# Moving 24 score matmuls of block 1 into the q, k, v stage, with k's weights loaded first and 18 weight chunks in block 6

## The chip, the cores and the metric

One Trainium2 chip, all eight cores, one batch element of the input on each; the cores don't talk to each other. The metric is the device time of the slowest core in microseconds (us). Of the kernel before three executions were timed: median 1710.99 us (1710.78 to 1711.27).

## The reference, cut to what matters

For each of 8 batch elements, x is 4096 x 1024, fp32:

```
q, k, v = x @ w_q, x @ w_k, x @ w_v                # 1024 -> 128
A = softmax(q @ k.T / sqrt(128))                   # 4096 x 4096
x = layernorm(x + (A @ v * mask) @ w_o)            # 128 -> 1024
g = silu(bitlinear(x, w_gate)) * bitlinear(x, w_up)
x = layernorm(x + bitlinear(g, w_down))            # 1024 -> 4096 -> 1024
```

`bitlinear` rounds its activations to 8 bits per token, and its weights to -1, 0 or 1 times the mean of their absolute values. That mean needs a whole pass over a matrix before the first weight can be rounded, so every weight is read twice (first pass: absolute sums, second pass: rounding), except for 16 chunks that are kept.

## The kernel before, in words

**q, k, v stage** (`for sb in range(NQB)` in `pe_program`, L1054 on). x comes transposed in eight blocks of 512 tokens, 2 MB each, into four buffers `xts`. GpSimd's queue issues them (L467, L472): the weights of q, k and v in one transfer of 1.5 MB, then block 0 in four parts, then blocks 1 to 3; block sb from 4 on waits until the v matmuls of block sb-4 are done. In stage sb TensorE does 8 matmuls for k (L1066), turns the previous v (`v_turn`), does 8 for q (L1074), two score matmuls, 8 for v (L1084), and two more score matmuls. ScalarE copies k, q and v out of PSUM.

**Maxima.** The softmax's offset of a query is its greatest score, so every score is computed twice: once for the maximum, once for the exponential. A score matmul for a maximum (`score_slot`, L1021: 128 queries by 512 keys) writes one of **two** PSUM banks `ps_m`, used in turn; VectorE reduces it (`score_max`, L578) into a column of `mpar`. `slot()` on TensorE makes matmul number n wait until the reduction of number n-2 is done. A query block of 512 needs 32 of them. `block_max` folds them, TensorE turns the result (`turn_max`, L1030), and VectorE writes the offset row (`neg_row`, L590). The 32 of block 0 run in the q, k, v stage, four in each; those of block b+1 run during block b of the attention, spread by `MX_AT` over its 16 steps (2 or 3 each, none in the last two). Block 7 has none.

**Attention.** Eight query blocks b of 16 steps j, two key tiles of 128 a step. A step has four matmuls for scores (L1125, and L1127, which subtracts the offset), one `score_slot` behind each pair, and then `attend` of the step before (L1102, L1108: four matmuls). ScalarE takes the exponential of 128x1024 scores a step (L986). Beside that, a planner (`ATT_TWO`) gives each step one or two of the 192 weight chunks (128x1024, 0.5 MB): first pass by ScalarE and VectorE in turn (L928, L610), second pass by GpSimd (L503, L509) and then ScalarE or VectorE (L937, L601). Chunks 0 to 63 and 128 to 159 are first passes, 64 to 127 and 160 to 191 second ones. A step may not have chunks for two steps behind each complete sum (`SUM_AT`, `SC_AT`). Before, `ATT_TWO` gives 23 chunks to each of blocks 4, 5 and 6 and 19 to block 7, 169 in all (`N_LAST`).

**FFN.** The other 23 chunks are spread over the first 20 of the 8 x 32 FFN steps (`FFN_CH`), and from `N_LAST` on they are rounded by ScalarE alone. Each step is 8 matmuls for gate (L1211) and 8 for up (L1218). SyncE's queue issues all weight loads in order (`w_load`, L330), each behind the wait for the chunk that had its slot, with the loads of x (L312), the row sums (L387) and the transposing DMA of the FFN's input (`turn_x`, L338) between them. w_o is its first transfer (L297); the first weight chunk waits for x's block 6.

Of the kernel before, what the change touches and what calls it, by code (L numbers as in the profile page):

```python
# [14 lines left out]
P = 128  # L15
# [5 lines left out]
NQB = 8  # L21
# [28 lines left out]
NRG = 3  # L50
QSRC = (4, 5, 1, 0, 2, 6, 3)

N_LAST = 169


CH = []
# [45 lines left out]


ATT_TWO = [(1, 4, 7, 10, 13)] * 3 + [(4, 7, 10, 13)]
ATT_TWO += [(1, 3, 5, 7, 9, 11, 13)] * 3 + [range(6)]
ATT_CH = {}
SUM_AT, SC_AT = [], []
_n, _wait = 0, 0
# [39 lines left out]
for _i in range(NCH):  # L148
# [15 lines left out]
    if _i not in MOVED:  # L164
# [2 lines left out]
    _last[_s] = _i  # L167


MX_AT = [2, 2, 3, 2, 2, 3, 2, 2, 3, 2, 2, 3, 2, 2, 0, 0]  # L170

SEMS = ["idn", "cst", "zr", "ldw", "ldo", "ldm", 
        "pq", "pk", "pv", "pvt", "eq", "ek", "ev", "evt",
        "mx", "mxr", "mcol", "mrow", "rsc", "ss", "pexp", "av", "hev", "wob",
        "wav", "waa", "wacc", "wsc", "wy", "wz", "wq", "wqv", "vst",
# [14 lines left out]
def build_program():  # L190
    nc = bass.Bass("TRN2", target_bir_lowering=False)
    xT = nc.dram_tensor("xT", [NQB, P, NHC, 512], F32R, kind="ExternalInput").ap()
    x = nc.dram_tensor("x", [S, D], F32, kind="ExternalInput").ap()
    w_qkv = nc.dram_tensor("w_qkv", [P, NHC, 3 * DH], F32R, kind="ExternalInput").ap()
    w_o = nc.dram_tensor("w_o", [DH, D], F32, kind="ExternalInput").ap()
    mask = nc.dram_tensor("mask", [DH, 1], I32, kind="ExternalInput").ap()
    wgT = nc.dram_tensor("wgT", [D, FF], F32, kind="ExternalInput").ap()
# [8 lines left out]
    def at(name, kb, shape, dt):  # L206
        return nc.alloc_sbuf_tensor_at(name, shape, dt, offset=BASE + int(kb * KB))
# [16 lines left out]
    keep = [at("keep%d" % i, 4 * i, [P, 1024], F32) for i in range(16)]  # L224
    junk = at("junk", 188, [P, 2, 1024], F32)
    wof = at("wof", 184, [P, D], F32)
    wqkv = at("wqkv", 188, [P, NHC, 3 * DH], F32R)
    vt = at("vt", 200, [P, 512], F32R)
    rsrow = at("rsrow", 202, [1, 512], F32)

# [26 lines left out]
    onesf = small("onesf", [P, P], F32, 512)  # L257
    ones_r = small("ones_r", [P, P], F32R, 512)
    wpar = small("wpar", [P, 96], F32, 384)
    mpar = small("mpar", [P, 8, 4], F32, 128)  # L260
    rinv = small("rinv", [P, NT], F32, 128)
    mcol = small("mcol", [P, 4], F32R, 16)
    maskf = small("maskf", [P, 1], F32, 4)
# [30 lines left out]


    def sp_program(sy):
        sy.dma_start(out=wof[:], in_=w_o).then_inc(sm["ldo"], 16)  # L297

        def x_load(t):
            if t >= NT:  # L300
                return
# [88 lines left out]


        sy.wait_ge(sm["ldx2"], 32)
        n_ld = 0
        for b in range(NQB):
            for j in range(16):
# [69 lines left out]
    def pool_program(gp):  # L465
        def xt_load(sb):
            gp.dma_start(out=xts[:, sb % NXT, :, :], in_=xT[sb]  # L467
                         ).then_inc(sm["ldx%d" % (sb % NXT)], 16)

        gp.dma_start(out=wqkv[:], in_=w_qkv).then_inc(sm["ldw"], 16)  # L470
        for a in range(4):
            gp.dma_start(out=xts[:, 0, 2 * a:2 * a + 2, :], in_=xT[0, :, 2 * a:2 * a + 2, :]  # L472
                         ).then_inc(sm["lx%d" % a], 16)
        for sb in range(1, NXT):
            xt_load(sb)
        gp.memset(identf[:], 0.0).then_inc(sm["idn"], 1)
        gp.wait_ge(sm["idn"], 1)
        gp.affine_select(out=identf[:], in_=identf[:],
                         compare_op=ALU.not_equal, fill=1.0, base=0,
                         pattern=[[-1, P]], channel_multiplier=1  # L480
                         ).then_inc(sm["idn"], 1)
        gp.memset(mhalf[:], -0.5).then_inc(sm["idn"], 1)
        gp.dma_start(out=maskf[:], in_=mask).then_inc(sm["ldm"], 16)
        pows = [0]

        def rstd(k):

            vep, rst = (vep1, rst1) if k[0] == 1 else (vep2, rst2)
            pows[0] += 1
            gp.wait_ge(sm["ve"], pows[0])  # L490
            gp.tensor_tensor(rst[:], vep[:], mhalf[:], ALU.pow).then_inc(sm["pw"], 1)  # L491

        def w_shift(i):

            _, w, r, c = CH[i]
            src = wst[SLOT[i]]
            if i in MOVED:
                src = keep[i - MOVED[0]]
                sem, n = FREE[PREV[i]]
                gp.wait_ge(sm[sem], n)  # L500
            else:
                gp.wait_ge(sm["wl%d" % SLOT[i]], 16 * USE[i])
            gp.tensor_scalar(wst[SLOT[i]][:], src[:], wscal[:, w:w + 1], MAGIC,  # L503
                             ALU.mult, ALU.add).then_inc(sm["wy"], 1)
            n_y[0] += 1
            if not ON_ACT[i]:

                gp.wait_ge(sm["wy"], n_y[0])
                gp.tensor_scalar(wst[SLOT[i]][:], wst[SLOT[i]][:], MAGIC + 1.0,  # L509
                                 MAGIC - 1.0, ALU.min, ALU.max).then_inc(sm["wz"], 1)  # L510

        n_y = [0]
        for sb in range(NXT, NQB):
            gp.wait_ge(sm["pv"], sb - NXT + 1)
            xt_load(sb)
        gp.wait_ge(sm["idn"], 3)
        gp.wait_ge(sm["wsc"], 1)
        for b in range(NQB):
            for j in range(16):
                for i in ATT_CH[(b, j)]:  # L520
                    if i == ND1:
                        gp.wait_ge(sm["wsc"], 2)
                    if CH[i][0] == 2:
                        w_shift(i)
                if b == NQB - 1 and j == 9:
                    rstd((1, 0))
        for t in range(3):
            for ob in range(NOB):
                if ob == 1:
                    rstd((1, t + 1))  # L530
                for i in FFN_CH.get(t * NOB + ob, []):
                    w_shift(i)
        for t in range(3, NT):
            if t < LAG + 1 + NPL:
                rstd((2, t - LAG - 1))
            elif t % 2 == 0:
                rstd((2, t - 4))
            if t + 1 < NT:
                rstd((1, t + 1))
            if t >= NPL + 4 and t % 2 == 0:  # L540
                rstd((2, t - 3))
        for t in range(NT - 4, NT):
            rstd((2, t))


    def dve_program(v):
# [26 lines left out]
            v.tensor_scalar(mrow[:, z // 4, (z % 4) * P:(z % 4 + 1) * P], onesf[:], 0.0,  # L573
                            None, ALU.mult).then_inc(sm["zr"], 1)

        def score_max(c, q):
            b = slot()
            v.tensor_reduce(mpar[:, c, q:q + 1], ps_m[:, b, :], AX.X, ALU.max  # L578
                            ).then_inc(sm["mxr"], 1)

        def block_max():

            v.wait_ge(sm["mxr"], n_mx[0])
            v.tensor_reduce(mcol[:], mpar[:].rearrange("p c q -> p q c"), AX.X, ALU.max
                            ).then_inc(sm["mcol"], 1)

        def neg_row(b):
# [244 lines left out]


        for c in range(NQB):
            for q in range(4):
                score_max(c, q)
        block_max()
        v.wait_ge(sm["pv"], NQB)
        v.wait_ge(sm["ldo"], 16)
        v.wait_ge(sm["ldm"], 16)  # L840
        neg_row(0)
        v.tensor_scalar(wob[:], wof[:], maskf[:], None, ALU.mult).then_inc(sm["wob"], 1)
        for b in range(NQB):
            m = 0
            for j in range(16):
                n_sl = MX_AT[j] if b < NQB - 1 else 0
                for _ in range(min(n_sl, 2)):
                    score_max(m // 4, m % 4)
                    m += 1
                if (b, j) in SC_AT:  # L850
                    k = SC_AT.index((b, j))
                    w_scale(2 * k, 2 + k)
                if j == 12 and b >= 1:
                    row_inv(b - 1)
                if n_sl == 3:
                    score_max(m // 4, m % 4)
                    m += 1
                if m == 32 and n_sl:
                    block_max()
                for i in ATT_CH[(b, j)]:  # L860
                    chunk(i)
                if (b, j) in SUM_AT:
# [146 lines left out]
    def pe_program(pe):  # L1009
# [44 lines left out]
            i.then_inc(sm["pvt"], 1)  # L1054

        pe.wait_ge(sm["cst"], 5)
        pe.wait_ge(sm["ldw"], 16)
        for sb in range(NQB):
            if sb >= 1:
                pe.wait_ge(sm["ldx%d" % (sb % NXT)],  # L1060
                           16 * (sb // NXT + (1 if sb % NXT else 0)))
                pe.wait_ge(sm["ek"], sb)
            for hc in range(NHC):
                if sb == 0 and hc % 2 == 0:
                    pe.wait_ge(sm["lx%d" % (hc // 2)], 16)
                i = pe.matmul(ps_a[:, 1, :], wqkv[:, hc, DH:2 * DH],  # L1066
                              xts[:, sb % NXT, hc, :],
                              start=(hc == 0), stop=(hc == NHC - 1))
            i.then_inc(sm["pk"], 1)
            if sb >= 1:  # L1070
                v_turn(sb - 1)
                pe.wait_ge(sm["eq"], sb)
            for hc in range(NHC):
                i = pe.matmul(ps_a[:, 0, :], wqkv[:, hc, 0:DH], xts[:, sb % NXT, hc, :],  # L1074
                              start=(hc == 0), stop=(hc == NHC - 1))
            i.then_inc(sm["pq"], 1)
            pe.wait_ge(sm["ek"], sb + 1)
# [2 lines left out]
            score_slot(sb, 1)  # L1080
            if sb >= 1:
                pe.wait_ge(sm["ev"], sb)
            for hc in range(NHC):
                i = pe.matmul(ps_a[:, 2, :], wqkv[:, hc, 2 * DH:3 * DH],  # L1084
                              xts[:, sb % NXT, hc, :],
                              start=(hc == 0), stop=(hc == NHC - 1))
            i.then_inc(sm["pv"], 1)
# [23 lines left out]

        row_at = {0: n_mx[0]}
        for b in range(NQB):
            m = 0
            for j in range(16):
                g = 16 * b + j
                n_sl = MX_AT[j] if b < NQB - 1 else 0
                if j == 0:
                    pe.wait_ge(sm["mxr"], row_at[b])
                if g >= 2:  # L1120
# [1 line left out]
                for c in range(2):  # L1122
# [5 lines left out]
                                  start=False, stop=True)  # L1128
                    if c == 1:
                        i.then_inc(sm["ss"], 1)  # L1130
                    if c < n_sl:
                        score_slot(m // 4, 4 * (b + 1) + m % 4)
                        m += 1
                if (b, j) in SC_AT:
                    k = SC_AT.index((b, j))
                    sum_weights(1 + k, 2 * k, 2 + k)
# [4 lines left out]
                    row_at[b + 1] = n_mx[0]  # L1141
                if g >= 1:
                    attend(g - 1)
                if n_sl == 3:
                    score_slot(m // 4, 4 * (b + 1) + m % 4)
                    m += 1
        attend(127)

        def down(t):
# [130 lines left out]
```

## Time and profile before

| | us |
|---|---|
| three timed executions, median | 1710.99 (1710.78 to 1711.27) |
| the profiled execution, its own time | 1712.03 |
| its slowest core (6), first to last instruction | 1710.5 |
| the other cores | 1704.9 to 1709.7 |
| mean granted TensorE clock, every core | 0.994 |
| first matmul; first of attention; first of block 7; first of the FFN | 13.3; 77.9; 345.9; 380.5 |

Times of the trace count from the first instruction of core 6. TensorE's busy time counts overlapping, pipelined matmuls, so that a full row doesn't prove that it works at its peak: the distance from one start to the next tells more. "Idle before" names what ended an engine's wait.

### The profile page before, as it was taken

The page shows a single profiled execution, that of the slowest core. Times are in us where ns is not written, and L with a number is a line of the kernel's source. Part 1 is how long each engine was busy: PE and PEld are TensorE (multiplying, and loading weights), DVE is VectorE, ACT ScalarE, POOL GpSimd, SP SyncE. Part 2 cuts the span into 40 slices and gives each one's busy share as a digit, 9 for nine tenths or more (in the row PEclk, how much of TensorE's full clock was granted, in tenths as well). Part 3 has the DMA queues.
Part 4 walks back from the last instruction along what each step waited for, and adds up shares of the span by engine and source line. Part 5 has one row for each costly group of instructions (what it writes and reads, how often), then busy time and mean ns, then how long its engine had stood idle before and what let it go on. Part 6 is the DMA issues. An engine that isn't in the chain of part 4 may idle for free.

```text
span 1710.5 us, 23893 instructions; the slowest of 8 cores (1704.9 to 1710.5 us)
## 1 busy us (share of the span) xinstructions
PE 1657.9 (97%) x7524; PEld 841.0 (49%) x7524; DVE 1253.1 (73%) x2094; ACT 473.8 (28%) x630; POOL 187.4 (11%) x204
## 2 busy tenths in 40 slices
PE   6999999999899999999999999999999999999995
PEld 4776667654344444444444444444444444444442
DVE  2488787847778887777777868787877777777754
ACT  1377788784411111111111111111111111111110
POOL 1000299134200000000000000000000000000000
PEclk9999999999999999999999999999999999999998
DMA  9999199978543346566575655555555556565655
GB/s 298 317 277 302 55 276 316 322 217 248 137 128 81 81 135 143 166 145 168 146 163 154 163 152 155 137 147 154 130 154 136 154 133 166 151 158 157 150 119 186
DMA packets 231721, 298.31 MB, mean 174 GB/s; under 512 B 176432, under 2 KB 186672, under 8 KB 218032
## 3 DMA queue, kind: packets, MB, share of 16 engines
q1 hardware_dynamic: 229728, 278.45, 60.3%
q0 software_dynamic: 1872, 18.35, 3.4%
q8 instruction: 64, 1.05, 0.3%
q14 instruction: 57, 0.47, 0.1%
HBM read 230.69 MB, written 24.12 MB: 149 GB/s over the span
## 4 chain that ended last, share of the span: by engine, by line
PE 89%; DVE 4%; issue 2%; DMA 2%; ACT 1%; SPq 0%; POOL 0%; DVEq 0%; POOLq 0%; ACTq 0%
PE ps_a L1218 24%; PE ps_a L1211 23%; PE ps_y L1168 19%; PE ps_m L1021 4%; PE ps_y L1159 3%; PE ps_a L1125 3%; PE ps_a L1127 3%; PE ps_y L1102 3%; PE ps_y L1108 3%; DMA ring<-dq 1%; PE ps_a L1074 1%; DMA xts<-xT 1%; DVE h L805 1%; PE ps_a L1084 1%; PE ps_m L1043 1%
## 5 line engine op out<-in xcount | busy, mean ns | idle before, releaser
L1218 PE MATMUL ps_a<-wu,xq 128*128 128x512 fp8e4 x2048 | 484.6, 379 | 8.8 <-DVE h L805 8.6
L1211 PE MATMUL ps_a<-wg,xq 128*128 128x512 fp8e4 x2048 | 485.0, 380 | 0.0
L998 ACT ACTIVATE sg<-ps_a,sgu 128x512 f32<-128x512 f32 x256 | 175.8, 687 | 926.2 <-PE ps_a L1211 905.3
L1218 PEld LDWEIGHTS ps_a<-wu,xq 128*128 128x128 f16 x2048 | 199.3, 98 | 254.5 <-issue 17.5
L1211 PEld LDWEIGHTS ps_a<-wg,xq 128*128 128x128 f16 x2048 | 198.2, 98 | 243.7 <-issue 10.1
L805 DVE TENSOR_TENSOR h<-sg,ps_a 128x512 f32<-128x512 f32 x256 | 175.2, 684 | 184.1 <-PE ps_a L1218 177.3
L578 DVE TENSOR_REDUCE mpar<-ps_m 128x1 f32<-128x512 f32 x256 | 170.3, 687 | 81.0 <-PE ps_m L1021 79.1
L1168 PE MATMUL ps_y<-ring,ss 128*128 128x512 fp8e4 x896 | 198.0, 379 | 1.8 <-DVE cc L760 1.8
L808 DVE TENSOR_REDUCE hmx<-h 128x1 f32<-128x512 f32 x256 | 175.7, 686 | 26.8 <-DVE h L805 0.5
L491 POOL TENSOR_TENSOR rst<-vep,mhalf 128x1 f32<-128x1 f32 x64 | 35.1, 548 | 1256.6 <-DVE vep L640 1256.6
L1168 PE MATMUL ps_y<-ring,hqT 128*128 128x512 fp8e4 x656 | 148.3, 383 | 6.3 <-DMA ring<-dq 5.2
L986 ACT ACTIVATE pt<-ps_a 128x1024 fp32r<-128x1024 f32 x128 | 130.6, 1022 | 64.8 <-PE ps_a L1127 64.5
L1168 PEld LDWEIGHTS ps_y<-ring,ss 128*128 128x128 f16 x896 | 87.7, 98 | 107.7 <-issue 2.3
L1168 PEld LDWEIGHTS ps_y<-ring,hqT 128*128 128x128 f16 x656 | 64.6, 99 | 85.7 <-issue 10.1
L503 POOL TENSOR_SCALAR wst<-wst,wscal 128x1024 f32<-128x1024 f32 x80 | 99.1, 1254 | 65.1 <-DVE wscal L627 53.4
L1125 PE MATMUL ps_a<-qt,kt 128*128 128x512 f32 x256 | 101.9, 398 | 1.8 <-DVE mrow L590 1.0
L1021 PE MATMUL ps_m<-kt,qt 128*128 128x512 f32 x256 | 100.2, 402 | 1.8 <-DVE mpar L578 0.9
L1127 PE MATMUL ps_a<-mrow,e 128*128 128x512 f32 x256 | 101.3, 396 | 0.0
L760 DVE TENSOR_TENSOR cc<-ps_y,cc 128x512 f32<-128x512 f32 x70 | 48.4, 692 | 52.7 <-PE ps_y L1168 47.5
L1102 PE MATMUL ps_y<-pt,vtok 128*128 128x512 f32 x256 | 80.9, 397 | 1.5 <-ACT pt L986 1.4
L1108 PE MATMUL ps_y<-pt,ones_r 128*1 128x512 f32 x256 | 80.1, 394 | 0.0
L829 DVE TENSOR_SCALAR hf<-h,hs 128x4096 f16<-128x4096 f32 x32 | 75.3, 2353 | 4.0 <-DVE ysc L823 0.8
(106 smaller groups left out, 1348.0 us busy)
## 6 DMA issues: line engine op xcount, KB each, us to landing
ring<-dq SPq DMA_DIRECT2D x98, 1024.0 KB, 6.5
wst<-wdT SPq DMA_DIRECT2D x64, 512.0 KB, 8.9
wst<-wgT SPq DMA_DIRECT2D x48, 512.0 KB, 8.3
wst<-wuT SPq DMA_DIRECT2D x48, 512.0 KB, 7.5
xb<-x SPq DMA_DIRECT2D x32, 512.0 KB, 4.9
out<-xb SPq DMA_DIRECT2D x32, 512.0 KB, 3.0
xts<-xT POOLq DMA_DIRECT2D x7, 2048.0 KB, 16.9
keep<-wgT SPq DMA_DIRECT2D x8, 512.0 KB, 12.5
```

What stands on the lines that cost most here:

```text
L578: v.tensor_reduce(mpar[:, c, q:q + 1], ps_m[:, b, :], AX.X, ALU.max).then_inc(sm["mxr"], 1)
L805: v.tensor_tensor(h[:, sl], sg[:, k % 2, :], ps_a[:, 2 + k % 2, :], ALU.mult).then_inc(sm["hm"], 1)
L808: st(v.tensor_reduce(hmx[:, ob:ob + 1], h[:, sl], AX.X, ALU.max, apply_absolute_value=True))
L998: s.activation(sg[:, k % 2, :], ps_a[:, k % 2, :], ACTF.Silu, bias=0.0, scale=sgu[:, t % 4, 0:1]).then_inc(sm["sil"], 1)
L1021: pe.matmul(ps_m[:, k, :], qt[:, qtile * P:(qtile + 1) * P], kt[:, c * 512:(c + 1) * 512], start=True, stop=True).then_inc(sm["mx"], 1)
L1102: pe.matmul(ps_y[:, 0, :], vtok[:, kc, :], pt[:, g % 3, c, :], start=(kc == 0), stop=(kc == 31))
L1108: i = pe.matmul(ps_y[0:1, 1, :], ones_r[:, 0:1], pt[:, g % 3, c, :], start=(kc == 0), stop=(kc == 31))
L1125: pe.matmul(ps_a[:, bk, :], kt[:, kc * P:(kc + 1) * P], qt[:, b * 512:(b + 1) * 512], start=True, stop=False)
L1127: i = pe.matmul(ps_a[:, bk, :], e0[:], mrow[:, b % 2, :], start=False, stop=True)
L1168: i = pe.matmul(ps_y[:, bank, :], lhs[:, oc, :], ring[:, q % NRG, oc, :], start=(oc == 0), stop=(oc == 15))
L1211: i = pe.matmul(ps_a[:, k % 2, :], xq[:, t % 2, ic, :], wg8[:, ic, ob * 512:(ob + 1) * 512], start=(ic == 0), stop=(ic == NHC - 1))
L1218: i = pe.matmul(ps_a[:, 2 + k % 2, :], xq[:, t % 2, ic, :], wu8[:, ic, ob * 512:(ob + 1) * 512], start=(ic == 0), stop=(ic == NHC - 1))
```

## The change

- **Stage.** From stage 2 on, TensorE does four more score matmuls a stage: queries of block 1 against the keys of stage sb-2. Two stand at the head of the stage, directly behind the two that end the stage before; two stand behind `v_turn`. 24 in all. VectorE reduces them in the same order.
- **Later ones.** The remaining 200 score matmuls keep the pattern of `MX_AT` and move up: block 0 does the last 8 of block 1 and 24 of block 2, and so on; block 6 does the last 8 (in steps 0 to 3), block 7 none. `mpar` has two halves and moves to another address.
- **Loads.** The weights come as three transfers of 0.5 MB: k's first, then x's block 0, then q's, then v's, then x's blocks 1 to 3. TensorE waits for each. w_o's load moves behind the wait for x's block 6.
- **Chunks.** Block 6 has 18 chunks in place of 23, block 7 has 21 in place of 19 (two a step in steps 0 to 6), the FFN 26 in place of 23. The sum of the down weights comes to step 7 of block 7 (before: 4), its scale to step 9 (before: 6).

```diff
-N_LAST = 169
+N_LAST = 166
-ATT_TWO += [(1, 3, 5, 7, 9, 11, 13)] * 3 + [range(6)]
+ATT_TWO += [(1, 3, 5, 7, 9, 11, 13)] * 2 + [(4, 10)] + [range(8)]
...
-MX_AT = [2, 2, 3, 2, 2, 3, 2, 2, 3, 2, 2, 3, 2, 2, 0, 0]
+SLOTS = [(1, c, q) for c in (6, 7) for q in range(4)]
+SLOTS += [(b, c, q) for b in range(2, NQB) for c in range(8) for q in range(4)]
+MX_AT = {}
+_n = 0
+for _b in range(NQB):
+    for _j in range(16):
+        k = min((2, 2, 3, 2, 2, 3, 2, 2, 3, 2, 2, 3, 2, 2, 0, 0)[_j], len(SLOTS) - _n)
+        MX_AT[_b, _j] = SLOTS[_n:_n + k]
+        _n += k
...
 def sp_program(sy):
-        sy.dma_start(out=wof[:], in_=w_o).then_inc(sm["ldo"], 16)
...
         sy.wait_ge(sm["ldx2"], 32)
+        sy.dma_start(out=wof[:], in_=w_o).then_inc(sm["ldo"], 16)
...
 def pool_program(gp):
-        gp.dma_start(out=wqkv[:], in_=w_qkv).then_inc(sm["ldw"], 16)
+        gp.dma_start(out=wkqv[:, 0, :, :], in_=w_kqv[0]).then_inc(sm["ldw0"], 16)
         for a in range(4):
             gp.dma_start(out=xts[:, 0, 2 * a:2 * a + 2, :], in_=xT[0, :, 2 * a:2 * a + 2, :]
                          ).then_inc(sm["lx%d" % a], 16)
+        for k in (1, 2):
+            gp.dma_start(out=wkqv[:, k, :, :], in_=w_kqv[k]).then_inc(sm["ldw%d" % k], 16)
...
 def dve_program(v):
         for c in range(NQB):
+            for q in range(4 if c >= 2 else 0):
+                score_max(1, c - 2, q)
             for q in range(4):
-                score_max(c, q)
-        block_max()
+                score_max(0, c, q)
+        block_max(0)
...
 def pe_program(pe):
         for sb in range(NQB):
+            if sb >= 2:
+                pe.wait_ge(sm["eq"], 2)
+                pe.wait_ge(sm["ek"], sb - 1)
+                score_slot(sb - 2, 4)
+                score_slot(sb - 2, 5)
...
             if sb >= 1:
                 v_turn(sb - 1)
+                if sb >= 2:
+                    score_slot(sb - 2, 6)
+                    score_slot(sb - 2, 7)
                 pe.wait_ge(sm["eq"], sb)
+            if sb == 0:
+                pe.wait_ge(sm["ldw1"], 16)
...
+            if sb == 0:
+                pe.wait_ge(sm["ldw2"], 16)
```

## Rows read from the trace of the kernel before

**Rows 1.** The page: busy us (share of the span) xinstructions by engine.

```profile
PE 1657.9 (97%) x7524; PEld 841.0 (49%) x7524; DVE 1253.1 (73%) x2094; ACT 473.8 (28%) x630; POOL 187.4 (11%) x204
```

**Rows 2.** Windows: q, k, v stage; block 6; block 7.

```profile
core 6: us, PE busy (x) PEld busy (x) DVE busy (x) ACT busy (x) POOL busy (x), PEclk, DMA share, GB/s
20.00:40.00 20.00, 19.18 (x82) 15.19 (x81) 6.44 (x10) 6.95 (x11) 1.05 (x2) 1.00 1.03 333
...
307.33:345.93 38.60, 38.24 (x165) 26.07 (x165) 34.16 (x47) 28.86 (x40) 0.00 (x0) 1.00 1.00 322
...
345.93:380.17 34.24, 32.85 (x137) 21.32 (x138) 17.16 (x28) 28.02 (x36) 16.36 (x13) 1.00 0.73 192
```

**Rows 3.** The chain that ended last, first stages: start us, us, what.

```profile
3.85 15.00 DMA xts<-xT
...
20.18 3.43 PE ps_a L1074 x8
...
27.42 1.82 PE ps_a L1066 x8
...
34.18 1.82 PE ps_a L1066 x8
```

**Rows 4.** DMA issues of the first 5 us: KB each, median us to landing.

```profile
wqkv<-w_qkv POOLq DMA_DIRECT2D x1, 1536.0 KB, 9.8
wof<-w_o SPq DMA_DIRECT2D x1, 512.0 KB, 4.0
...
xts<-xT POOLq DMA_DIRECT2D x1, 2048.0 KB, 20.9
xts<-xT POOLq DMA_DIRECT2D x1, 512.0 KB, 15.0
```

**Rows 5.** Timeline at the end of stage 1: start us, us.

```profile
33.56 0.61 PE L1021 MATMUL ps_m<-kt,qt 128*128 128x512 f32 x2
...
34.01 1.98 PE L1066 MATMUL ps_a<-xts,wqkv 128*128 128x512 f32 x8
34.06 1.29 DVE L578 TENSOR_REDUCE mpar<-ps_m 128x1 f32<-128x512 f32 x2 [0.98 <-PE ps_m L1021]
```

**Rows 6.** Timeline, a score matmul of block 6 that waits for its bank.

```profile
328.54 2.10 DVE L578 TENSOR_REDUCE mpar<-ps_m 128x1 f32<-128x512 f32 x3
...
329.37 0.47 PE L1021 MATMUL ps_m<-kt,qt 128*128 128x512 f32 x1 [0.23 <-DVE mpar L578]
...
329.68 0.40 PE L1125 MATMUL ps_a<-qt,kt 128*128 128x512 f32 x1
```

**Rows 7.** TensorE's timeline, two steps without a score matmul for maxima.

```profile
341.63 0.40 PE L1125 MATMUL ps_a<-qt,kt 128*128 128x512 f32 x1
...
343.48 0.40 PE L1125 MATMUL ps_a<-qt,kt 128*128 128x512 f32 x1
```

**Rows 8.** Timeline of block 7, ScalarE and TensorE.

```profile
354.00 1.00 ACT L986 ACTIVATE pt<-ps_a 128x1024 fp32r<-128x1024 f32 x1
...
355.95 1.00 ACT L986 ACTIVATE pt<-ps_a 128x1024 fp32r<-128x1024 f32 x1
...
369.49 1.15 ACT L937 ACTIVATE wd<-wst,nmag 128x1024 fp8e4<-128x1024 f32 x1 [1.05 <-POOL wst L503]
...
371.70 0.70 PE L1102 MATMUL ps_y<-pt,vtok 128*128 128x512 f32 x2 [0.76 <-ACT pt L986]
```

**Rows 9.** SyncE's and TensorE's timeline around the second FFN tile.

```profile
396.84 6.51 SPq L338 DMA_TRANSPOSE xq<-xf  x1
...
410.05 1.90 PE L1211 MATMUL ps_a<-wg,xq 128*128 128x512 fp8e4 x8
```

**Rows 10.** Windows behind the gap between stage and attention (columns as in rows 2).

```profile
76.00:78.00 2.00, 0.53 (x5) 0.39 (x6) 1.16 (x3) 0.39 (x1) 0.00 (x0) 1.00 1.02 340
...
78.00:80.00 2.00, 2.00 (x6) 1.60 (x7) 1.08 (x2) 0.06 (x1) 0.00 (x0) 0.61 0.98 324
...
82.00:84.00 2.00, 2.00 (x10) 1.40 (x10) 2.00 (x4) 1.69 (x2) 0.00 (x0) 1.00 0.69 217
```

More of the change, by code:

```diff
@@ L167 @@
     _last[_s] = _i
-MX_AT = [2, 2, 3, 2, 2, 3, 2, 2, 3, 2, 2, 3, 2, 2, 0, 0]
-SEMS = ["idn", "cst", "zr", "ldw", "ldo", "ldm",
+SLOTS = [(1, c, q) for c in (6, 7) for q in range(4)]
[7 more added lines that the diff above has]
+        _n += k
+assert _n == len(SLOTS)
+SEMS = ["idn", "cst", "zr", "ldw0", "ldw1", "ldw2", "ldo", "ldm",
         "pq", "pk", "pv", "pvt", "eq", "ek", "ev", "evt",
@@ L193, in build_program @@
     x = nc.dram_tensor("x", [S, D], F32, kind="ExternalInput").ap()
-    w_qkv = nc.dram_tensor("w_qkv", [P, NHC, 3 * DH], F32R, kind="ExternalInput").ap()
+    w_kqv = nc.dram_tensor("w_kqv", [3, P, NHC, DH], F32R, kind="ExternalInput").ap()
     w_o = nc.dram_tensor("w_o", [DH, D], F32, kind="ExternalInput").ap()
@@ L226, in build_program @@
     wof = at("wof", 184, [P, D], F32)
-    wqkv = at("wqkv", 188, [P, NHC, 3 * DH], F32R)
+    wkqv = at("wkqv", 188, [P, 3, NHC, DH], F32R)
     vt = at("vt", 200, [P, 512], F32R)
@@ L259, in build_program @@
     wpar = small("wpar", [P, 96], F32, 384)
-    mpar = small("mpar", [P, 8, 4], F32, 128)
+    mpar = at("mpar", 180, [P, 2, 8, 4], F32)
     rinv = small("rinv", [P, NT], F32, 128)
@@ L574, in dve_program, with score_max, block_max @@
                             None, ALU.mult).then_inc(sm["zr"], 1)
-        def score_max(c, q):
-            b = slot()
-            v.tensor_reduce(mpar[:, c, q:q + 1], ps_m[:, b, :], AX.X, ALU.max
+        def score_max(b, c, q):
+            k = slot()
+            v.tensor_reduce(mpar[:, b % 2, c, q:q + 1], ps_m[:, k, :], AX.X, ALU.max
                             ).then_inc(sm["mxr"], 1)
-        def block_max():
+            if b and (c, q) == (7, 3):
+                block_max(b)
+        def block_max(b):
             v.wait_ge(sm["mxr"], n_mx[0])
-            v.tensor_reduce(mcol[:], mpar[:].rearrange("p c q -> p q c"), AX.X, ALU.max
+            v.tensor_reduce(mcol[:], mpar[:, b % 2, :, :].rearrange("p c q -> p q c"), AX.X, ALU.max
                             ).then_inc(sm["mcol"], 1)
@@ L843, in dve_program @@
         for b in range(NQB):
-            m = 0
             for j in range(16):
[L846 to L849, printed above, removed]
+                for b_, c, q in MX_AT[b, j][0:2]:
+                    score_max(b_, c, q)
                 if (b, j) in SC_AT:
@@ L854, in dve_program @@
                     row_inv(b - 1)
[L855 to L859, printed above, removed]
+                for b_, c, q in MX_AT[b, j][2:]:
+                    score_max(b_, c, q)
                 for i in ATT_CH[(b, j)]:
@@ L1056, in pe_program @@
         pe.wait_ge(sm["cst"], 5)
-        pe.wait_ge(sm["ldw"], 16)
+        pe.wait_ge(sm["ldw0"], 16)
         for sb in range(NQB):
+            if sb >= 2:
[3 more added lines that the diff above has]
+                score_slot(sb - 2, 5)
             if sb >= 1:
@@ L1065, in pe_program @@
                     pe.wait_ge(sm["lx%d" % (hc // 2)], 16)
-                i = pe.matmul(ps_a[:, 1, :], wqkv[:, hc, DH:2 * DH],
+                i = pe.matmul(ps_a[:, 1, :], wkqv[:, 0, hc, :],
                               xts[:, sb % NXT, hc, :],
@@ L1071, in pe_program @@
                 v_turn(sb - 1)
+                if sb >= 2:
+                    score_slot(sb - 2, 6)
+                    score_slot(sb - 2, 7)
                 pe.wait_ge(sm["eq"], sb)
+            if sb == 0:
+                pe.wait_ge(sm["ldw1"], 16)
             for hc in range(NHC):
-                i = pe.matmul(ps_a[:, 0, :], wqkv[:, hc, 0:DH], xts[:, sb % NXT, hc, :],
+                i = pe.matmul(ps_a[:, 0, :], wkqv[:, 1, hc, :], xts[:, sb % NXT, hc, :],
                               start=(hc == 0), stop=(hc == NHC - 1))
@@ L1082, in pe_program @@
                 pe.wait_ge(sm["ev"], sb)
+            if sb == 0:
+                pe.wait_ge(sm["ldw2"], 16)
             for hc in range(NHC):
-                i = pe.matmul(ps_a[:, 2, :], wqkv[:, hc, 2 * DH:3 * DH],
+                i = pe.matmul(ps_a[:, 2, :], wkqv[:, 2, hc, :],
                               xts[:, sb % NXT, hc, :],
@@ L1113, in pe_program @@
         for b in range(NQB):
-            m = 0
             for j in range(16):
                 g = 16 * b + j
-                n_sl = MX_AT[j] if b < NQB - 1 else 0
+                sl = MX_AT[b, j]
                 if j == 0:
@@ L1130, in pe_program @@
                         i.then_inc(sm["ss"], 1)
-                    if c < n_sl:
-                        score_slot(m // 4, 4 * (b + 1) + m % 4)
-                        m += 1
+                    if c < len(sl):
+                        score_slot(sl[c][1], 4 * sl[c][0] + sl[c][2])
                 if (b, j) in SC_AT:
@@ L1143, in pe_program @@
                     attend(g - 1)
-                if n_sl == 3:
-                    score_slot(m // 4, 4 * (b + 1) + m % 4)
-                    m += 1
+                if len(sl) == 3:
+                    score_slot(sl[2][1], 4 * sl[2][0] + sl[2][2])
         attend(127)
@@ L1262 @@
         np.asarray(L0_attn_head_dim_mask, dtype=np.int32).reshape(DH, 1))
-    w_qkv = np.stack([np.asarray(w, dtype=np.float32).reshape(NHC, P, DH)
-                      for w in (L0_attn_w_q, L0_attn_w_k, L0_attn_w_v)])
-    w_qkv = np.ascontiguousarray(
-        w_qkv.transpose(2, 1, 0, 3).reshape(P, NHC, 3 * DH))
+    w_kqv = np.stack([np.asarray(w, dtype=np.float32).reshape(NHC, P, DH)
+                      for w in (L0_attn_w_k, L0_attn_w_q, L0_attn_w_v)])
+    w_kqv = np.ascontiguousarray(w_kqv.transpose(0, 2, 1, 3))
     w_o = np.ascontiguousarray(np.asarray(L0_attn_w_o, dtype=np.float32))
@@ L1273 @@
     in_maps = [{
-        "xT": xT[b], "x": x[b], "w_qkv": w_qkv,
+        "xT": xT[b], "x": x[b], "w_kqv": w_kqv,
         "w_o": w_o, "mask": mask, "wgT": wgT, "wuT": wuT, "wdT": wdT,
```

## The prediction

> **What bounds the kernel now.** The page comes first: TensorE is busy 97% of the span, VectorE 73%, every other engine far less [rows 1]. So time is TensorE's, and a change that only moves its matmuls from one full stretch into another gains nothing by that alone. The windows show whether the two stretches are full [rows 2]: the q, k, v stage from 20 us on is busy 19.18 of 20 us (what is missing is stage 0), block 6 of the attention 38.24 of 38.60, block 7 32.85 of 34.24. VectorE has 6.44 us of work in 20 in the stage and 34.16 in 38.60 in block 6: that is what the change evens out. Then the chain shows what the start waits for: x's block 0 lands at 18.85, q's matmuls start at 20.18, k's of stage 1 at 27.42, of stage 2 at 34.18, so a steady stage takes 6.76 us [rows 3]. Before 18.85 time is the DMA's. Last, the timeline at the end of a stage [rows 5]: two score matmuls start at 33.56, the next k matmul at 34.01, so one costs 0.23 us of TensorE; VectorE starts on the first at 34.06, 0.50 us after it began, and needs 1.29 us for both. Until now 1.8 us of other matmuls follow each pair, and nobody waits.
>
> **The start.** Ahead of x's block 0 go 1.0 MB less on GpSimd's queue (q's and v's weights) and 0.5 MB less on SyncE's (w_o) [rows 4]. The price per MB: x's block 1 lands at 4.36 + 20.9 = 25.26, the last part of block 0 at 3.85 + 15.0 = 18.85, so 2 MB take 6.4 us, 3.2 us a MB. Block 0 should be there 4.8 us earlier, at 14.05, q's weights 1.6 us later, at 15.65, v's at 17.25. From q's start to k of stage 1 it is 27.42 - 20.18 = 7.24 us [rows 3], so compute could reach stage 1 at 15.8 + 7.24 = 23.0. But ahead of x's block 1 only w_o is gone: it lands 1.6 us earlier, at 23.7. Stage 1 starts at 23.8 to 23.9: **-3.5 us**. Bounds: -1.6 if stage 1 keeps only what w_o frees, -4.4 if the 23.0 holds. The later blocks of x are ready: block 2 at about 30, needed at 32. Two more issues (a few tenths each on GpSimd) go ahead of blocks 1 to 3 and of its constants; all of that has several us of cover.
> The Trainium skill (DMA: Bandwidth & Descriptors, section on the anatomy of one DMA by the gpsimd path) fits a transfer as 2.0 us plus bytes over 436e3 per us. By that, w_o's 0.5 MB would bring x's block 1 only 1.2 us forward, and the sum would be 0.4 us higher; the trace's slope is the slower one, 3.2 us a MB with other traffic beside it.
>
> **24 matmuls into stages 2 to 7.** 4 x 0.233 = 0.93 us a stage: **+5.6**. VectorE has room (8 reductions, 5.2 us in a stage of 9).
>
> **A wait that they bring.** Two of the four stand directly behind the two that end the stage before: four in a row on two banks. The third needs the first's reduction, the fourth the second's. Let the first start at 0. Its reduction begins at 0.50 and takes 0.69, done at 1.19. In the one place where the trace shows such a wait [rows 6], the reduction begins at 328.54, so is done at 329.23, the matmul starts at 329.37, 0.14 later, and the next follows after 0.31 in place of 0.23. So the third starts at 1.33 (unhindered: 0.47). The second reduction ends at 0.50 + 1.29 = 1.79; the fourth starts at 1.93, and k's matmuls at 2.24 in place of 0.93. That is 1.3 us a stage in which TensorE stands still with eight ready k matmuls queued behind the wait; 6 stages: **+7.8**. ScalarE's copies wait for k and only move along. Bounds: 7.2 (no slow restart) to 8.6 (0.31 for both). A stage becomes 6.76 + 0.93 + 1.31 = 9.0 us. The pair behind `v_turn` has 1.8 us of k ahead of it, 1.8 us of q behind it: no wait.
>
> **Blocks 0 to 5** keep their 32 slots and their chunks: 0. SyncE's weight loads get 9 us more head start, but VectorE, ScalarE and GpSimd don't wait for them in 80 to 345 us anyway.
>
> **Block 6** has 8 slots in place of 32: 24 x 0.233 = 5.6 us. Steps without a slot start 343.48 - 341.63 = 1.85 us apart [rows 7]. Of its 38.60 us [rows 2] 160 matmuls explain 37.2, the turn at the end 0.5; some waits of 0.2 to 0.3 us as in [rows 6] should go too: **-6.0**, bounds -5.0 and -6.7. Could ScalarE hold it up? A step with exponential and chunk takes it 1.95 us [rows 8], without chunk about 1.0; 9 of the 18 chunks are its own, so about 25 us of 32: no. That is what 18 chunks are for; 23 would be close.
>
> **Block 7** has seven steps with two chunks in place of five, paced by ScalarE at 1.95 against 1.85: +0.2. Then the scale for the last chunks comes after step 9, behind VectorE's statistics of the first FFN tile (`pre_stats`, step 8), where it used to come first. ScalarE waits in order for GpSimd's first shift, and the next exponential behind it. Today's like of it is ScalarE's wait of 1.05 us, which reaches TensorE as 0.76 [rows 8]. I take 0.8 more of it: **+1.0** for the block, bounds -1.2 (the stall of today goes) and +2.5.
>
> **FFN.** Three more chunks for ScalarE, 1.15 us each [rows 8], beside steps of 16 matmuls with a single Silu on ScalarE: hidden; uncovered it would be 3.4. Five weight loads fall from before x's blocks to FFN step 2, in SyncE's queue ahead of the row sums and of the second tile's transposing DMA. That starts at 396.84, is 6.51 us in the issuing alone, and TensorE goes on with it at 410.05 without a wait [rows 9]; it would start about 1 us later, and how much of the 6.7 us behind the issue is landing the rows don't say. **+0.3**, bounds -0.5 and +2. `mpar`'s address, the layout of the weights and w_o's later load cost 0: it takes 4.0 us to land [rows 4], is issued when x's block 6 is there, and is wanted when the stage is over; uncovered it would be those 4.0.
>
> **Sum.** -3.5 + 5.6 + 7.8 - 6.0 + 1.0 + 0.3 = **+5.2 us**, on the profiled execution's 1712.0 (span 1710.5, plus 1.5 around it): 1717.2. The runs' median is 1.0 lower, so **1716.2**. I call 0.2%, 3.4 us, what a measurement can tell from no change. The forecast's own range is 1712.5 to 1720.
>
> **Rivals.**
> 1. *The hand-over is nearly free*: faster. The mechanism is the third and fourth matmul at the head of stages 2 to 7. If a bank were free early enough, the sum is 5.2 - 7.8 = -2.6: 1708.4. The sign turns where the wait is 0.43 us a stage in place of 1.3; half the wait, 0.65, gives 1712.3, no change. For it: in the attention TensorE hardly waits for reductions. Against: there other matmuls always stand between, and 1.79 us until the second reduction is done is read directly [rows 5]. 14%.
> 2. *The clock falls.* Behind the near-idle end of the stage (0.53 busy of 2 us in 76 to 78) the granted clock is 0.61, about the lower level of 1.2 GHz, and 6 matmuls pass in 2 us where 10 pass later [rows 10]: 1.6 us lost in 4 us. If the stall in every stage did that, six times: +10, 1726. Against: in block 7 TensorE stood 0.76 us [rows 8] and the clock there is 1.00 throughout [rows 2]. The Trainium skill (TensorE: Matmul & The Clock Gate, section on a second HAM failure mode, psum-queue depth-cycling) says that micro-idles between groups as PSUM banks are cycled can make the clock oscillate; by that rule this would be the case, but the trace so far disagrees at gaps of this size. 5%.
> 3. *The start gains nothing*, because the queues share the DMA engines and x's block 1 lands as before: 1719.7. For it: they are saturated (share 1.03 in [rows 2]). Against: 0.5 MB less goes ahead. 5%.
> 4. *The end of attention pays more*: the transposing DMA of the second tile comes late, or the late scale stalls longer, 3 to 4 us: 1719 to 1720.5. 10%.
>
> **How the numbers follow.** Forecast 66%, of it 14% under 1714.4 (same) and 52% above. Rival 1: 9% faster, 5% same. Rivals 2, 3 and 4: slower, 20%. So faster 9%, same 19%, slower 72%. The range 1712 to 1721 holds the forecast's, rivals 3 and 4 and the half-sized wait; outside are the free hand-over and the clock.
>
> **What would show it.** Stages 2 to 7 start their k matmuls 9.0 us apart (7.7 would be rival 1), the third score matmul idles about 0.9 us for `mpar`, attention's first matmul is at 87.8, not 77.9; stage 1 starts near 23.9; block 6 takes 32.6 us; block 7 about 35; from the FFN's first matmul on, the two traces run parallel. If the attention begins before 84, the main step is wrong.

## The result and the profile after

The changed kernel takes 1717.62 us (median of 6 executions; the kernel before, 1711.13 in the same session): ratio 1.0037, 95% interval 1.0025 to 1.0049. It is slower by 6.3 us (4.3 to 8.4); forecast were +5.2 and 1716.2, range 1712 to 1721. Some executions of every version run in a slower state, here one of the six (1811.67): the medians in this document count them, the ratios leave them out.

To see where the time goes, both traces are cut at the same instructions, on all eight cores, and averaged, because the slowest core is another one in each profile (6 before, 1 after). "k1" is the first k matmul of stage 1, "tail" runs from the last matmul pair of w_o to the end.

| us, mean of 8 cores | to k1 | k1 to attention | blocks 0 to 5 | block 6 | block 7 | FFN to tail | tail | span, mean | slowest |
|---|---|---|---|---|---|---|---|---|---|
| before | 27.85 | 50.62 | 229.40 | 38.56 | 34.54 | 1203.88 | 123.04 | 1707.9 | 1710.5 |
| after | 25.85 | 64.27 | 229.41 | 32.15 | 34.53 | 1205.19 | 121.99 | 1713.4 | 1716.2 |
| difference | -2.00 | **+13.65** | 0.0 | **-6.42** | 0.0 | +1.3 | -1.0 | +5.5 | +5.7 |
| forecast | -3.5 | +13.4 | 0 | -6.0 | +1.0 | +0.3 | 0 | +5.2 | |

The page's busy times, as [rows 1]:

```profile
PE 1664.7 (97%) x7524; PEld 842.7 (49%) x7524; DVE 1252.6 (73%) x2093; ACT 474.2 (28%) x631; POOL 187.3 (11%) x205
```

The share doesn't show the loss. The timeline at the end of stage 1 does, as [rows 5]:

```profile
32.44 0.61 PE L1031 MATMUL ps_m<-kt,qt 128*128 128x512 f32 x2
...
32.94 2.10 DVE L590 TENSOR_REDUCE mpar<-ps_m 128x1 f32<-128x512 f32 x3 [0.98 <-PE ps_m L1031]
...
33.78 1.07 PE L1031 MATMUL ps_m<-kt,qt 128*128 128x512 f32 x2 [0.72 <-DVE mpar L590]
...
34.68 1.98 PE L1082 MATMUL ps_a<-xts,wkqv 128*128 128x512 f32 x8
```

The third score matmul starts 1.34 us behind the first (worked out ahead: 1.33), k's matmuls 2.24 us behind it (2.24), where four unhindered matmuls would have let them start at 0.93. "0.72" is only the idle time before the third; the fourth waits as well, inside the 1.07 of the pair. The chain of the same core, as [rows 3], gives the period of a stage:

```profile
3.86 11.67 DMA xts<-xT
...
16.95 3.77 PE ps_a L1095 x8
...
22.72 3.15 PE ps_a L1107 x8
...
26.33 1.83 PE ps_a L1082 x8
...
34.85 1.82 PE ps_a L1082 x8
...
43.85 1.91 PE ps_a L1082 x8
```

43.85 - 34.85 = 9.0 us against 6.76 [rows 3]. In the start, the last part of x's block 0 lands 4.4 us sooner on the mean of the cores (14.84 against 19.27; 15.53 against 18.85 on the two slowest ones), but stage 1 starts only 2.0 us sooner. Windows of the bubble in front of the attention, of block 6 and of block 7, as [rows 2, 10]:

```profile
88.00:90.00 2.00, 0.60 (x7) 0.29 (x5) 1.07 (x3) 0.59 (x1) 0.00 (x0) 1.00 0.03 8
90.00:92.00 2.00, 1.64 (x4) 1.39 (x5) 0.87 (x2) 0.00 (x0) 0.00 (x0) 0.57 0.00 0
...
319.93:352.09 32.16, 32.02 (x141) 22.26 (x141) 16.92 (x21) 25.92 (x35) 0.00 (x0) 1.00 0.98 315
352.09:386.63 34.54, 33.07 (x138) 21.25 (x138) 18.93 (x29) 28.36 (x38) 11.44 (x9) 1.00 0.72 215
```

Block 6 is as full as a block can be (32.02 of 32.16); block 7 is what it was.

### The profile page after: what moved, and what is told of

The parts are those of the page before. It is cut to its first block, busy times and chain, and to the rows that moved or that the text cites. A ratio compares the mean times of both kernels' runs of the same rounds, so it can differ in the third digit from the quotient of the medians.

```text
span 1716.2 us, 23907 instructions; the slowest of 8 cores (1709.3 to 1716.2 us)
## 1 busy us (share of the span) xinstructions
PE 1664.7 (97%) x7524; PEld 842.7 (49%) x7524; DVE 1252.6 (73%) x2093; ACT 474.2 (28%) x631; POOL 187.3 (11%) x205
## 3 DMA queue, kind: packets, MB, share of 16 engines
q8 instruction: 64, 1.05, 0.2%
## 4 chain that ended last, share of the span: by engine, by line
PE 80%; DVE 6%; POOL 5%; issue 5%; ACT 2%; DMA 1%; SPq 0%; DVEq 0%; POOLq 0%; ACTq 0%
PE ps_a L1238 23%; PE ps_a L1231 22%; PE ps_y L1188 19%; POOL wst L515 4%; PE ps_y L1179 3%; PE ps_m L1031 2%; PE ps_a L1147 2%; PE ps_a L1149 2%; PE ps_y L1125 2%; PE ps_y L1131 2%; DVE h L819 1%; PE ps_a L1095 1%; PE ps_a L1107 1%; PE ps_a L1082 1%; PE ps_m L1053 1%
## 5 line engine op out<-in xcount | busy, mean ns | idle before, releaser
L1231 PE MATMUL ps_a<-wg,xq 128*128 128x512 fp8e4 x2048 | 485.4, 380 | 0.4 <-DMA xq<-xf 0.4
L1231 PEld LDWEIGHTS ps_a<-wg,xq 128*128 128x128 f16 x2048 | 198.4, 98 | 244.7 <-issue 11.5
```

Source lines behind the costliest of these rows:

```text
L1231: i = pe.matmul(ps_a[:, k % 2, :], xq[:, t % 2, ic, :], wg8[:, ic, ob * 512:(ob + 1) * 512], start=(ic == 0), stop=(ic == NHC - 1))
```

## The experiments

The theory: 24 matmuls cost the stage what they cost, 0.93 us a stage, and give back the same in block 6; the loss is the wait for a bank, 1.3 us six times. Rivals: VectorE or the loads of x make the stage long; the stall is a restart, not a wait per matmul. Each line gives the median, the ratio to the kernel before in the same session (1711.98 for the first four, 1711.24 for the others) and the stretches of the table above.

| | median us | ratio (95%) | to k1 | k1 to attention | blocks 0 to 5 | block 6 | block 7 | FFN to tail |
|---|---|---|---|---|---|---|---|---|
| e1_spread | 1708.66 | 0.9980 (0.9971 to 0.9989) | 25.56 | 56.07 | 229.09 | 32.15 | 34.52 | 1204.76 |
| e2_start_only | 1709.70 | 0.9987 (0.9978 to 0.9996) | 25.31 | 50.84 | 229.24 | 38.54 | 34.54 | 1204.11 |
| e3_four_at_head | 1725.10 | 1.0068 (1.0049 to 1.0087) | 25.79 | 71.97 | 228.82 | 32.15 | 34.53 | 1204.73 |
| e4_wo_first | 1718.33 | 1.0036 (1.0022 to 1.0050) | 25.88 | 64.31 | 229.08 | 32.16 | 34.53 | 1204.90 |
| e5_warm | 1708.97 | 0.9990 (0.9981 to 1.0000) | 24.94 | 56.70 | 229.12 | 32.15 | 34.53 | 1204.28 |
| e6_23_chunks | 1708.71 | 0.9986 (0.9977 to 0.9996) | 25.23 | 56.26 | 228.74 | 32.13 | 35.22 | 1204.18 |
| e7_row_early | 1704.90 | 0.9959 (0.9945 to 0.9973) | 24.94 | 54.36 | 227.53 | 31.80 | 34.47 | 1204.04 |
| e8_chunks_only | 1710.98 | 0.9999 (0.9990 to 1.0008) | 27.13 | 50.65 | 229.41 | 38.30 | 34.52 | 1204.81 |

The granted clock differs from core to core in these stretches. Where it fell once more to 0.50, the stretch is longer: by 0.9 us in blocks 0 to 5 (e1: 228.4 on the two cores where it did not fall, 229.3 on the six where it fell once), by 1.3 in the FFN (the kernel before: 1203.7 on the seven cores where it fell once, 1205.0 on core 2, where it fell twice).

**e1_spread.** The same matmuls, never two together:

```diff
-                score_slot(sb - 2, 4)      # two at the head of the stage
-                score_slot(sb - 2, 5)
...
             for hc in range(NHC):          # the loops of k, q and v alike
                 i = pe.matmul(...)
+                spread()                   # behind every third one: the next of the 8
```

> The changed kernel, with the eight score matmuls of stages 2 to 7 one by one behind every third k, q or v matmul instead of in pairs. Theory (the bank wait at the head of the stage costs 1.3 us six times): a stage falls from 9.03 to 7.7 us, the attention starts near 82.5 us instead of 90.4, the whole is 7.5 to 8 us faster than the changed kernel, 1709.5 to 1710.5, slightly under the kernel before. Rival (the stage is long because VectorE or the loads of x are the limit there): a stage stays at 8.5 us or more and the whole gains under 3 us.

The timeline from one stage into the next:

```profile
40.67 0.84 PE L1092 MATMUL ps_a<-xts,wkqv 128*128 128x512 f32 x3
41.35 0.39 PE L1031 MATMUL ps_m<-kt,qt 128*128 128x512 f32 x1
...
48.34 0.84 PE L1092 MATMUL ps_a<-xts,wkqv 128*128 128x512 f32 x3
49.02 0.39 PE L1031 MATMUL ps_m<-kt,qt 128*128 128x512 f32 x1
```

The period is 48.34 - 40.67 = 7.67 us, no wait is left, and k1 to attention falls by 8.2 us with the same work on every engine. The cause is shown: the order of the matmuls, not their number, VectorE or the loads. The whole, against the kernel before, turns from +0.37% into -0.20%; the median is 0.8 us below the range that was expected.

**e3_four_at_head.** The pair behind `v_turn` goes to the head as well.

```diff
                 score_slot(sb - 2, 5)
+                score_slot(sb - 2, 6)
+                score_slot(sb - 2, 7)
...
-                    score_slot(sb - 2, 6)
-                    score_slot(sb - 2, 7)
```

> The changed kernel with all four extra score matmuls at the head of the stage, so that four in a row wait for a bank instead of two. Theory (each waiting matmul is paced by one reduction, 0.60 to 0.69 us): a stage grows from 9.03 to 9.8 to 9.9 us, the whole is 5 us slower than the changed kernel, about 1722.5. Rival (the cost is one restart of TensorE per stage, not one per waiting matmul): a stage stays within 0.2 us of 9.03 and the whole within 1 us.

```profile
45.96 1.07 PE L1031 MATMUL ps_m<-kt,qt 128*128 128x512 f32 x2 [0.72 <-DVE mpar L590]
47.38 1.07 PE L1031 MATMUL ps_m<-kt,qt 128*128 128x512 f32 x2 [0.35 <-DVE mpar L590]
48.28 2.03 PE L1084 MATMUL ps_a<-xts,wkqv 128*128 128x512 f32 x8
...
58.27 2.00 PE L1084 MATMUL ps_a<-xts,wkqv 128*128 128x512 f32 x8
```

The period grows to 9.99 us, a little more than the expected 9.8 to 9.9: a wait for each matmul, as the theory says. But the whole is 2.6 us above the expected 1722.5, and k1 to attention grows by 7.7 us, where six times 0.95 is 5.7. The other 2.0 are the clock, which was the second rival of the prediction. Windows of the last head on core 3:

```profile
86.00:88.00 2.00, 1.40 (x4) 0.54 (x4) 1.75 (x4) 0.00 (x0) 0.00 (x0) 1.00 0.59 240
88.00:90.00 2.00, 2.00 (x5) 1.69 (x6) 1.27 (x2) 0.00 (x0) 0.00 (x0) 0.50 0.02 8
90.00:92.00 2.00, 2.00 (x10) 1.52 (x10) 0.00 (x0) 0.12 (x1) 0.00 (x0) 0.65 0.00 0
```

Behind four waits in a row the granted clock fell to 0.50, the level of 1.2 GHz, and k's eight matmuls took 3.4 us where they take 2.0. It fell behind the first head on cores 0, 3 and 4, behind a later one on each of the other five (on core 1 at 44.4, where 44 to 48 us has a mean of 0.57), and behind the last again on cores 3 and 4: 10 of the 48 heads. k1 to attention is 71.4 to 71.7 us on the six cores where it fell once and 73.1 on the two where it fell twice, so a fall costs 1.6 us, and ten of them are 2.0 us on the mean of eight cores. Behind two waits, in the changed kernel, it was 1.00 on all eight cores in every window from 34 to 88 us. The Trainium skill (TensorE: Matmul & The Clock Gate, section on a second HAM failure mode, psum-queue depth-cycling) says that frequent short idle times between groups of matmuls, as PSUM banks are cycled, make the clock oscillate. The trace of e3 agrees behind 10 of 48 heads, that of the changed kernel behind none: here the rule did not decide.

**e2_start_only** and **e4_wo_first** take the start apart. e2 is the kernel before with the new loads alone; e4 is the changed kernel with

```diff
     def sp_program(sy):
+        sy.dma_start(out=wof[:], in_=w_o).then_inc(sm["ldo"], 16)
...
         sy.wait_ge(sm["ldx2"], 32)
-        sy.dma_start(out=wof[:], in_=w_o).then_inc(sm["ldo"], 16)
```

> The kernel before with only the new order of loads (k's weights first, w_o late). Theory of the prediction, corrected by the trace after: stage 1 starts 1 to 2 us earlier (26.0 in place of 27.3 to 27.9), the rest of the trace runs parallel, the whole is 1.5 to 2 us faster. The prediction's own term: 3.5 us faster. Rival (the start gains nothing, because x's block 1 lands when it did): 0.

> The changed kernel with w_o's load first on SyncE's queue again. Prediction's term: x's blocks 0 and 1 land 1.6 us later and so does stage 1, +1.6 us or more. Rival, from the trace after (w_o moved its 0.5 MB while GpSimd's queue had not delivered anything yet, and x's block 1 landed at 25.2 in both kernels): block 0 and block 1 land within 0.3 us of where they did, the whole stays within 0.5 us of the changed kernel.

e2: stage 1 starts 2.5 us sooner and the whole is 0.13% faster, 2.3 us: between the two numbers expected. e4: no difference from the changed kernel (k1 25.88 against 25.85). x's block 1 (2 MB), issued at 5.2 to 5.7, in e4:

```profile
xts<-xT POOLq DMA_DIRECT2D x1, 2048.0 KB, 20.1
```

In the changed kernel the same row has 19.8 (landing at 5.4 + 19.8 = 25.2), in the kernel before it landed at 25.26 [rows 4]. On the mean of the eight cores it lands at 25.5 in e4 and at 25.2 in the changed kernel, and two runs with the same loads differ by 0.5 there (the kernel before 25.8, e8 25.3). What comes first does pay: with w_o ahead, k's weights land 1.9 us later (8.08 against 6.14) and the last part of block 0 0.9 later (15.72 against 14.84), more than the 0.3 that the rival allowed. Stage 1 doesn't feel it. A part of w_o's 0.5 MB had been moved at 2 to 3 us, when the window of the kernel before already shows the DMA engines at 0.49 and that of the changed kernel shows 0.00: GpSimd's first transfer was not yet running.

**e5_warm.** The spread kernel with matmuls of constants between the first k matmuls:

```diff
+                    warm((0, 3, 3, 7)[hc // 2])    # that many matmuls of e0 and mrow
                     pe.wait_ge(sm["lx%d" % (hc // 2)], 16)
```

> The spread kernel (e1_spread) with 13 extra matmuls of constants between the first k matmuls, while x's block 0 arrives (they write a score bank that is overwritten later). In e1_spread and in the changed kernel q's matmuls of stage 0 run 0.43 to 0.47 us apart, half as fast as later ones. Theory: TensorE is at half rate there because it stood idle before, and 0.3 to 0.8 us are lost between the landing of x's block 1 (about 25.2) and its first k matmul: stage 0's q at full rate, stage 1 starts at 25.2 to 25.4, the whole 0.2 to 0.5 us faster than e1_spread. Rival (the end of stage 0 is compute, not the load): stage 1 starts at 23.5 to 24.5 and the whole is 1.5 us or more faster.

```profile
16.94 0.62 PE L1098 MATMUL ps_a<-xts,wkqv 128*128 128x512 f32 x2
17.40 1.98 PE L1110 MATMUL ps_a<-xts,wkqv 128*128 128x512 f32 x8
...
22.55 0.61 PE L1031 MATMUL ps_m<-kt,qt 128*128 128x512 f32 x2
25.19 2.02 PE L1098 MATMUL ps_a<-xts,wkqv 128*128 128x512 f32 x5 [2.02 <-DMA xts<-xT]
```

q's eight matmuls now take 1.98 us where the changed kernel has 3.77, v's 1.98 instead of 3.15, and then TensorE waits 2.02 us for x's block 1. On the mean of the cores stage 1 starts 0.2 us behind that landing (24.94 against 24.70), in e1 0.5 behind it (25.57 against 25.04), in the changed kernel 0.7 (25.85 against 25.16). The rest of the 0.6 us in the table is an earlier landing, which e7 has without these matmuls. The whole shows nothing of it: on cores 0, 2 and 3 the granted clock fell behind the wait, just as stage 1 began, and k1 to attention takes 57.6 to 57.7 us there, 56.1 to 56.2 on the other five. That shows both limits of the start: the slow first matmuls, and under 1 us below them the landing at about 25.

**e6_23_chunks** and **e8_chunks_only** test the chunk plan: the spread kernel with the old `N_LAST` and `ATT_TWO`, and the kernel before with the new ones.

> The spread kernel with the chunk plan of before (23 chunks in block 6, 19 in block 7, 23 in the FFN). Theory A (block 6 has room for 18 only, 23 make ScalarE, VectorE or the loads the limit): block 6 grows from 32.2 us to 33 or more, later chunks come late, the whole is 1 us or more slower than e1_spread. Theory B (the loads run 13 chunks ahead and ScalarE has 28 of 32 us to do): block 6 stays at 32.2, block 7 at 34.5, and the FFN loses the 1.2 us that its three extra chunks cost the changed kernel from the first to the last o_proj, so the whole is about 1 us faster than e1_spread.

> The kernel before with only the new chunk plan (18, 21 and 26 chunks; N_LAST 166). Prediction's terms: +1.0 for block 7, +0.3 for the FFN, block 6 unchanged at 38.6 or 0.3 less. From the trace after: block 7 +0 (34.5), FFN from first matmul to last o_proj +1.2. Either way +0.5 to +1.5 us in all. Rival (fewer chunks in block 6 free VectorE there even with 32 maxima): block 6 falls by 1 us or more and the whole is no slower.

With 23 chunks block 6 takes 32.13 us, with 18 it takes 32.15: it had room for all 23. Block 7 takes 0.7 us more with the old plan, nearly all of it on cores 3 and 6 (37.0 to 37.1 us against 34.5 to 35.0), where TensorE waited 1.9 to 2.0 us for ScalarE's exponential and the clock fell behind it. The FFN takes 0.6 less, the whole is the same (1708.71 and 1708.66). On the kernel before, the new plan changes the whole by nothing (0.9999), where 0.5 to 1.5 us were expected: the FFN has its 0.9 more, block 6 is 0.3 shorter, and the start, whose loads are the same, 0.7. Neither theory A nor B of e6 holds in full, and nothing in these runs shows a gain from 18 chunks.

**e7_row_early.** The spread kernel; stage 7 takes the last of block 1's maxima last, and TensorE's work around the offset row is reordered:

```diff
-        v_turn(NQB - 1)
-        pe.wait_ge(sm["eq"], NQB)
         turn_max(0)
-        pe.wait_ge(sm["evt"], NQB)        # now ahead of step 1
+        v_turn(NQB - 1)
+        pe.wait_ge(sm["eq"], NQB)
...
                     pe.matmul(ps_a[:, bk, :], kt[:, kc * P:(kc + 1) * P],
                               qt[:, b * 512:(b + 1) * 512], start=True, stop=False)
+                    if j == 0 and c == 0:
+                        pe.wait_ge(sm["mxr"], row_at[b])
```

> The spread kernel, with block 0's four maxima of stage 7 ahead of the last one of block 1, the turn of the maxima ahead of v's last turn, and the wait for the offset row behind the first score matmul. Theory (the 3.1 us between stage and attention are a chain reduction, fold, turn, row that begins too late): the gap from the last v matmul to the first subtraction matmul (L1149's kind) falls from about 3.5 us to 2, the attention starts 1.5 us earlier, the whole is 1 to 2 us faster than e1_spread. Rival (the gap is ScalarE's copy of v and its turn): under 0.5 us.

```profile
79.56 0.39 PE L1035 MATMUL ps_m<-kt,qt 128*128 128x512 f32 x1
80.41 0.40 PE L1044 MATMUL ps_m<-identr,mcol 128*1 128x128 f32 x4 [0.46 <-DVE mcol L598]
80.65 0.52 PE L1066 MATMUL ps_a<-identr,vt 128*128 128x128 f32 x4
81.00 0.47 PE L1167 MATMUL ps_a<-qt,kt 128*128 128x512 f32 x1
81.81 0.47 PE L1171 MATMUL ps_a<-mrow,e 128*128 128x512 f32 x1 [0.34 <-DVE mrow L604]
```

From the last score matmul of the stage to the first of the attention it is 1.4 us; in the spread kernel it is 3.2 (78.79 to 81.95). The gap gives 1.7 us (56.07 to 54.36), as expected. Blocks 0 to 5 give 1.6 more, which was not expected. The bubble no longer lets the clock fall at the start of the attention: its mean from 76 to 96 us is 1.00 on all eight cores, against 0.91 on six of eight in e1_spread. At 0.9 us for each of the six that is 0.7 on the mean. The other 0.9 is there on the two cores whose clock didn't fall in e1 either (228.4 against 227.5 to 227.6); the later wait at each block's first step may be its cause (block 6 has 0.35 less), which no run tests alone. At 1704.9 us, 0.9959 of the kernel before, it is the fastest version, beats both kernels, and gains more on e1_spread than the 1 to 2 us expected.

## Why the prediction was right or wrong

- **24 matmuls into the stage, +5.6, and the wait they bring, +7.8: right.** 13.4 forecast, 13.65 measured. The working from [rows 5, 6] gave the starts of the third score matmul and of k's first to 0.01 us. Of the 13.65, e1 puts 8.2 down to the wait and 5.5 to the matmuls. The bounds of the wait don't follow from its figures: without the slow restart k's matmuls start at 1.93 + 0.23 = 2.16, which is 1.23 a stage and 7.4 in six, not 7.2, and for 8.6 no working is given. The first rival fell.
- **Block 6, -6.0: right** (-6.4); the waits of 0.2 to 0.3 us went with the matmuls. The reason given beside it, that 18 chunks are what fits and that 23 would be close, is wrong: e6 has 23 in the same time.
- **The start, -3.5: mis-sized.** It measured -2.0 on the mean of the cores, -2.5 in e2, and a start with the same loads differs by 0.7 between two runs (27.85, and 27.13 in e8). Block 0 came nearly as worked out, 4.4 us sooner where 4.8 were forecast. Two steps failed. "Ahead of x's block 1 only w_o is gone: it lands 1.6 us earlier": it landed 0.6 earlier on the mean (25.2 against 25.8), hardly more than the 0.5 between two runs with the same loads, and moving w_o alone is worth 0.35 (e4). And "from q's start to k of stage 1 it is 7.24 us" was carried over as a constant: it became 9.4 us (16.95 to 26.33), mostly because v's matmuls fell into the slow stretch as well. So the attention begins 11.7 us later than before (90.1 against 78.5 on the mean), where 9.9 were forecast. The measured -2.0 lies inside the bounds of -1.6 and -4.4, but not for the reason given with -1.6, what w_o frees. The third rival (nothing gained) was half right: nearly right about the landing, wrong about the 2 us between landing and use.
- **Block 7, +1.0: wrong, it is 0.0.** The stall that was expected is there, but hardly longer: the timeline of the changed kernel has ScalarE waiting 1.25 us for the first shift, where [rows 8] has 1.05, and TensorE behind it 0.87, where it has 0.76. The two more steps with two chunks don't lengthen the block either.

```profile
373.85 0.56 POOL L503 TENSOR_TENSOR rst<-vep,mhalf 128x1 f32<-128x1 f32 x1 [54.95 <-DVE vep L654]
...
374.41 2.65 POOL L515 TENSOR_SCALAR wst<-wst,wscal 128x1024 f32<-128x1024 f32 x2
...
375.89 1.15 ACT L947 ACTIVATE wd<-wst,nmag 128x1024 fp8e4<-128x1024 f32 x1 [1.25 <-POOL wst L515]
```

- **FFN, +0.3: too small.** It is +1.3. The page's row of L1231 has 0.4 us of waiting for xq, the transposing DMA that was named. Compared at an equal clock it is +0.9: 1204.6 against 1203.7 on cores where the clock fell once, 1205.9 against 1205.0 where it fell twice; e8 has +0.8 of it with the chunk plan alone. The rest is that the clock fell 12 times on the eight cores together instead of 9, at 1.3 us each 0.5 on the mean. Why three more chunks cost 0.9 was not settled. The fourth rival, 3 to 4 us at the end of the attention or for the transposing DMA, fell.
- **The clock, rival 2: right to be there, rightly small.** In these runs it takes two more waits in a row, and even then it fell behind 10 of 48 heads only (e3).
- **The total is better than its terms.** Against the forecast the start missed by +1.5 us, the stage by +0.3, block 6 by -0.4, block 7 by -1.0, the FFN by +1.0 and the tail, which the change doesn't touch, by -1.0. That they cancel to 0.3 is luck; that the sign and the main term came out is not.
- The slowest core moved by 5.7 us in the profiles and 6.3 to 6.5 in the timed runs, where the sum of the means is 5.5. The tail alone is 121 to 126 us from core to core in the kernel before and 119 to 124 in the changed one; the means of the stretches say more than the slowest core does.

## What to carry to other kernels

Before matmuls are moved into a stretch that "has room" on the engine that empties their banks, look at what stands beside them there: with two banks the third of a row waits for the first's whole reduction, 1.3 us here for two extra matmuls, while the same matmuls one by one behind every third other one wait for nothing. Work that is moved between two full stretches of the bounding engine gains nothing by itself: between e2 (1709.70) and e1 (1708.66), which adds the 24 matmuls without a wait and the new chunk plan, there is 1.0 us, and their intervals overlap. Where a gap before use is taken from a trace, ask whether its matmuls ran at the full clock, and whether they will. And before a difference of 1 us in a long stretch is explained, compare cores on which the granted clock fell equally often.

## What the runs showed of the hardware

- A transfer of 0.5 MB on SyncE's queue at the very start delayed what came next on GpSimd's queue less and less: the first weights by 1.9 us, x's block 0 by 0.9, block 1 by 0.35 (e4 against the changed kernel, means of the cores). A part of it moved before GpSimd's first transfer did (DMA share 0.49 against 0.00 at 2 to 3 us).
- q's first matmuls ran at half pace, mostly 0.43 us from start to start, though the windows' clock column says 1.00 there; with constants multiplied in between, the same ones took 0.23. Ahead of the column's first change the pace of the matmuls tells more than the column.
- With four waiting matmuls in a row (e3: their starts 1.1, 0.6, 0.8 and 0.6 us behind the one before, where it is 0.23 without a wait) the clock fell behind 10 of 48 heads, with two (the changed kernel: 1.1 and 0.6) behind none of 48.
